# A graph layer on eight cores: last column chunk searched early, own scaling on GpSimd, scales of eight tiles worked out in fours

## Chip, cores and metric

One Trainium2 chip, all 8 of its cores, each with its own part of the work and no traffic between them. The metric is the device time of the slowest core in microseconds, the median of several executions. Engines are named as the profile names them: PE (TensorE), DVE (VectorE), ACT (ScalarE), POOL (GpSimd), SP (SyncE).

## What is computed

With N = 4096 nodes, 256 channels and a random 0/1 matrix `adj` (denser towards small indices):

```python
h = jnp.maximum(_layernorm(x, axis=-1), 0.0)
A = adj + jnp.eye(N)
deg = A.sum(axis=1)
dinv = jnp.where(deg > 0, jax.lax.rsqrt(deg), 0.0)
A = A * dinv[:, None] * dinv[None, :]
R = h[:2048] @ weightr
D = h[2048:] @ weightd
out = A @ jnp.concatenate([R, D], axis=0) + bias
return x + jax.nn.leaky_relu(out, negative_slope=0.01)
```

## The kernel before

A core owns 512 nodes (4 own tiles of 128) and computes their 512 output rows. The other 3584 nodes are 28 tiles (0 to 27), each of 128 nodes. For its 512 rows of `adj` a core holds the transposed columns in `adjT`, loaded by SP in 7 chunks of 4 tiles (1 MB each). To scale another node's features it also needs that node's degree, so the sum of its whole row of `adj` (4096 numbers). It is only needed where the node is connected to one of the core's own nodes: DVE searches a chunk of `adjT` for the largest entry of each node (`find_needed`, L360 to L363), makes a list of row numbers, and POOL fetches only those rows by indirect DMA, 17 KB each (features and `adj` row), tile by tile into a ring of 6 slots (`slots`, RING). A tile lands when all 16 DMA engines have delivered their rows of it. The host deals nodes to partitions (`dealt`, `engine_of`), which spreads the rows over the DMA engines.

The order of work on each engine is written out by hand:

- POOL waits for chunk 4 and then issues tile after tile (L233 to L254); tile t+6 waits until both DVE (`dve_taken`) and ACT (`act_summed`) are done with tile t.
- DVE norms the own rows, searches chunks 0 to 5, then takes tile after tile (`take_tile`): mean and variance, the sum of 1920 columns (L369), the rectified features into `g` (8 buffers, L375), the variance plus epsilon (L379). Between tiles it searches the last chunk (after tile 0), turns degrees into inverses and roots into scales for pairs of tiles (`invert_pair`, `scales_of_pair`), takes the own degrees (after tile 4) and scales the own rows (`scale_own`, L502 to L515, after tile 6).
- ACT sums the other 2176 columns of each tile (`sum_tile`, L266), takes the square roots for a pair (L279), and multiplies a pair's features by their scales (`scale_pair`, L287), for the first twelve tiles four tiles behind. It also copies results out of PSUM: the turned relu of a direct tile (`copy_turned`, L295, four times from tile 10 on, each time two tiles apart), its weighed form (L299) and the row of inverse roots (L323, at tile 9).
- PE adds each scaled tile into `z_ps` (`add_tile`, L606), and between tiles spreads the inverse roots (`spread_dinv`, after tile 3), adds the own tiles (`add_own`, after tiles 4, 6, 16 and 18), and turns and weighs the last four tiles' features, which go another way (`turn_direct`, after tiles 4, 6, 8 and 10; `weigh_direct`).

Tiles 0 to 13 are the first half, 14 to 23 the second; DVE's product for the first half (L526) stands behind its tile 16. Tiles 24 to 27 are the direct ones; the last is fetched in three parts.

Of the kernel before, what the change touches and what calls it, by code (L numbers as in the profile page):

```python
# [11 lines left out]
ALU = mybir.AluOpType  # L12
# [8 lines left out]
OWN_TILES = OWN // P  # L21
# [5 lines left out]
LAST = OTHERS - 1  # L27
DIRECT = tuple(range(OTHERS - 4, OTHERS))
DENSE_TILES = 2
PAIRS = DIRECT[0] // 2  # L30
CHUNK = 4
OTHER_CHUNKS = OTHERS // CHUNK
MASKS_FIRST = 6
NORM_DIRECT_AFTER = 4
OWN_COLUMNS_AFTER = 1
OPEN_AT = 4
RING = 6
BUFS = 8
LAGGING = 6
ACT_COLS = 2176  # L40
LAST_PARTS = [(0, 2048), (2048, 3328), (3328, 4096)]
DIRECT_ACT_COLS = 1536
# [1 line left out]
DEG_ROW_AT = 2  # L44
OWN_DEGREES_AT = 4
OWN_ROOT_AT = 5
SCALE_OWN_AT = 6
DINV_ROW_AT = 9
SPREAD_AFTER = 3
OWN_ADDS_AFTER = (4, 6, 16, 18)  # L50
# [4 lines left out]
EPS = 1e-5  # L55
# [9 lines left out]
def build_program():  # L65
# [15 lines left out]
    with ExitStack() as ctx:  # L81
# [80 lines left out]
        deg_turned = sem("deg_turned")  # L162
        own_inverse_ready = sem("own_inverse_ready")
        own_rooted = sem("own_rooted")
        own_ready = sem("own_ready")
        dinv_diag_ready = sem("dinv_diag_ready")
        dinv_row_made = sem("dinv_row_made")
# [48 lines left out]
        @block.gpsimd  # L216
        def _(pool):
            nc.gpsimd.memset(ones[:], 1.0)
            nc.gpsimd.memset(last_sums[:, 0:1], 1.0)
            nc.gpsimd.memset(ident[:], 0.0).then_inc(pool_step, 1)  # L220
            pool.wait_ge(pool_step, 1)
            nc.gpsimd.affine_select(out=ident[:], in_=ident[:], compare_op=ALU.not_equal, fill=1.0, base=0,
                                    pattern=[[-1, P]], channel_multiplier=1)
            nc.gpsimd.iota(code[:, 0:DIRECT[0]], pattern=[[P, DIRECT[0]]], base=-NONE, channel_multiplier=1,
                           allow_small_or_imprecise_dtypes=True)
            nc.gpsimd.iota(code[:, DIRECT[0]:LAST], pattern=[[P, LAST - DIRECT[0]]], base=-NONE, channel_multiplier=1,
                           allow_small_or_imprecise_dtypes=True)
            nc.gpsimd.iota(code[:, LAST:], pattern=[[0, 1]], base=-NONE, channel_multiplier=1,
                           allow_small_or_imprecise_dtypes=True).then_inc(consts_ready, 1)
            for s in (3, 4, 5):  # L230
                nc.gpsimd.memset(slots[:, s, :], 0.0).then_inc(slot_cleared[s], 1)  # L231

            pool.wait_ge(columns_in[OPEN_AT], 16)  # L233
            for t in range(OTHERS):
                pool.wait_ge(fetch_ready, t + 1)
                if t < RING:
                    pool.wait_ge(slot_cleared[t], 1)
                else:
                    pool.wait_ge(dve_taken, t - RING + 1)
                    pool.wait_ge(act_summed, t - RING + 1)  # L240
                at = bass.IndirectOffsetOnAxis(ap=fetch[:, t:t + 1], axis=0)
                if t < DIRECT[0]:
                    nc.gpsimd.indirect_dma_start(  # L243
                        out=slots[:, t % RING, :], out_offset=None, in_=table[:, :], in_offset=at,
                        bounds_check=DIRECT[0] * P - 1, oob_is_err=False).then_inc(got[t % RING], 16)
                elif t < LAST:
                    nc.gpsimd.indirect_dma_start(  # L247
                        out=slots[:, t % RING, C:ROW], out_offset=None, in_=direct_rows[:, :], in_offset=at,
                        bounds_check=(LAST - DIRECT[0]) * P - 1, oob_is_err=False).then_inc(got[t % RING], 16)
                else:  # L250
                    for n, (a, b) in enumerate(LAST_PARTS):
                        nc.gpsimd.indirect_dma_start(
                            out=slots[:, t % RING, C + a:C + b], out_offset=None, in_=last_parts[n][:, :],
                            in_offset=at, bounds_check=P - 1, oob_is_err=False).then_inc(got_last[n], 16)  # L254

        @block.scalar
        def _(act):
# [23 lines left out]
            def take_pair_roots(u):  # L281
                take_roots(u + 1, 2 * u, 2 * u + 2)

            def scale_pair(u):
                act.wait_ge(c_ready, u + 1)
                for t in (2 * u, 2 * u + 1):
                    nc.scalar.activation(g[:, t % BUFS, :], g[:, t % BUFS, :], ACT.Copy,  # L287
                                         scale=c[:, t:t + 1]).then_inc(g_ready, 1)

            def direct_roots(n):  # L290
                take_roots(PAIRS + n + 1, DIRECT[n], DIRECT[n] + 1)

            def copy_turned(n):
                act.wait_ge(relu_turn_made, n + 1)
# [5 lines left out]

            for t in range(DIRECT[0]):
                sum_tile(t)
                v = t // 2
                if t % 2 == 0:
                    if 0 <= v - 2 < LAGGING:
                        scale_pair(v - 2)
                else:
                    if 0 <= v - 1 <= LAGGING:
                        take_pair_roots(v - 1)
                    if v - 1 == LAGGING:  # L310
                        scale_pair(LAGGING)
                    if v > LAGGING:
                        take_pair_roots(v)
                        scale_pair(v)
# [31 lines left out]
        def _(dve):  # L346
# [34 lines left out]
            def take_tile(t):  # L381
                dve.wait_ge(got[t % RING], arrived(t))
                read = mark(nc.vector.bn_stats(stats[:, t, :], x_rows(t)))  # L383
                sum_columns(t, ACT_COLS, N, sum_dve[:, t:t + 1])
                dve.wait_ge(dve_step, read)
                step(nc.vector.bn_aggr(meanvar[:, t, :], stats[:, t, :]))
                mark(rectify(t))
                add_eps(t).then_inc(dve_taken, 1)

            def invert_degrees(s):  # L390
                step(nc.vector.scalar_tensor_tensor(out=product[:, s], in0=degree[:, s], scalar=FLOOR,
# [4 lines left out]

            def take_degrees(t0, t1):
                s = slice(t0, t1)
                dve.wait_ge(act_summed, t1)
                dve.wait_ge(dve_step, steps[0])  # L400
                step(nc.vector.scalar_tensor_tensor(out=degree[:, s], in0=sum_dve[:, s], scalar=1.0,
# [12 lines left out]
            def invert_pair(u):  # L414
                take_degrees(2 * u, 2 * u + 2)

            def scales_of_pair(u):
                make_scales(u + 1, 2 * u, 2 * u + 2).then_inc(c_ready, 1)

            def norm_direct():  # L420
                dve.wait_ge(x_direct_in, 16)
# [31 lines left out]
            def scale_direct(n):  # L453
                t = DIRECT[n]
                one = slice(t, t + 1)
                dve.wait_ge(rooted, PAIRS + n + 1)
# [39 lines left out]
            def own_degrees():  # L496
                dve.wait_ge(deg_turned, 1)
                step(nc.vector.tensor_scalar(own_in[:, :, 0], deg_ps[:, 0:OWN_TILES], FLOOR, None, ALU.max))
                nc.vector.reciprocal(own_inv[:], own_in[:]).then_inc(own_inverse_ready, 1)
                step(nc.vector.tensor_scalar(own_kept[:], own_in[:, :, 0], FLOOR, None, ALU.is_gt))  # L500

            def scale_own():  # L502
                dve.wait_ge(own_rooted, 1)
                step(nc.vector.tensor_tensor(own_fix[:], own_root[:], own_root[:], ALU.mult))
                step(nc.vector.tensor_tensor(own_fix[:], own_fix[:], own_in[:], ALU.mult))
                step(nc.vector.tensor_scalar(own_fix[:], own_fix[:], -0.5, 1.5, ALU.mult, ALU.add))
                step(nc.vector.tensor_tensor(own_root[:], own_root[:], own_fix[:], ALU.mult))
                step(nc.vector.tensor_tensor(dinv_own[:], own_root[:, :, 0], own_kept[:], ALU.mult))
                step(nc.vector.tensor_tensor(c_own[:], dinv_own[:], own_root[:, :, 1], ALU.mult))
                for o in range(OWN_TILES):  # L510
                    nc.vector.tensor_scalar(dinv_diag[:, o, :], ident[:], dinv_own[:, o:o + 1], None,
                                            ALU.mult).then_inc(dinv_diag_ready, 1)
                for o in range(OWN_TILES):
                    nc.vector.tensor_scalar(g_own[:, o, :], g_own[:, o, :], c_own[:, o:o + 1], None,
                                            ALU.mult).then_inc(own_ready, 1)  # L515

            def take_z(half):
                dve.wait_ge(dinv_row_ready, 1)
# [16 lines left out]
            norm_own()  # L535
            dve.wait_ge(consts_ready, 1)
            add_self_loops()
            for k in range(MASKS_FIRST):
                find_needed(k)
                if k == NORM_DIRECT_AFTER:  # L540
                    norm_direct()

            for t in range(DIRECT[0]):
                take_tile(t)
                if MASKS_FIRST + t < OTHER_CHUNKS:
                    find_needed(MASKS_FIRST + t)
                v = t // 2
                if t % 2 == 0:
                    if 0 <= v - 1 <= LAGGING:
                        invert_pair(v - 1)  # L550
                else:
                    if 0 <= v - 1 <= LAGGING:
                        scales_of_pair(v - 1)
                    if v > LAGGING:
                        invert_pair(v)
                        scales_of_pair(v)
                if t == OWN_DEGREES_AT:
                    own_degrees()
                if t == SCALE_OWN_AT:
                    scale_own()  # L560
                if t == TAKE_FIRST_AT:
                    take_z(0)
                if 0 <= t - SCALE_COLUMNS_AT < len(DIRECT):
# [203 lines left out]
```

## Time and profile before

| | us |
|---|---|
| median of 3 runs | 160.31 |
| lowest and highest run | 158.99, 160.38 |
| the profiled execution's own time | 160.0 |
| its span, first to last instruction, slowest core (core 2) | 158.2 |
| spans of the eight cores | 154.5 to 158.2 |
| DVE, PE, ACT, POOL busy on core 2 | 113.4, 110.4, 86.7, 48.1 |

The profile shows one execution on its slowest core. Times in its rows count from the span's start. A row of the timeline gives start, duration, engine, line of the kernel, operation, output and inputs, the number of instructions merged, and in brackets the idle time of that engine before them and what ended it. The share of DMA is the mean busy share of the core's 16 DMA engines.

### The profile page before, as it was taken

What the parts mean: (1) busy time and instruction counts of PE and PEld (TensorE: products, weight loads), DVE (VectorE), ACT (ScalarE), POOL (GpSimd) and SP (SyncE); (2) the same over time, 40 slices, a digit from 0 to 9 for tenths busy, and PEclk for the clock granted to TensorE, in tenths of its full rate; (3) what the DMA queues carried; (4) which work ended last, traced back from release to release, by engine and by line L of the source; (5) the groups of instructions that cost most, each with busy time, mean ns of one, the idle gap of its engine ahead of it and who ended that gap; (6) DMA issues with size and microseconds to landing.
All of it is one profiled execution on the core that took longest, in us unless ns stands there. A gap on an engine that the chain in (4) does not pass through costs nothing.

```text
span 158.2 us, 1261 instructions; the slowest of 8 cores (154.5 to 158.2 us)
## 1 busy us (share of the span) xinstructions
PE 110.4 (70%) x290; PEld 47.8 (30%) x290; DVE 113.4 (72%) x357; ACT 86.7 (55%) x120; POOL 48.1 (30%) x44
## 2 busy tenths in 40 slices
PE   0001999999923066468899629969999991699970
PEld 0000111211102022224364315343564440248840
DVE  0599988990998483999997165808889826678863
ACT  8993000000858392967998085780779555644740
POOL 8992000770115222206754211220251760000000
PEclk9999999999997559999999986999999999559999
DMA  4999999999999999986999999999999999952003
GB/s 117 243 282 331 333 344 356 327 342 301 350 339 326 326 299 330 352 299 238 332 286 299 304 339 326 357 343 335 343 330 351 331 325 313 339 207 123 12 0 133
DMA packets 6137, 45.74 MB, mean 289 GB/s; under 512 B 2236, under 2 KB 2237, under 8 KB 3063
## 3 DMA queue, kind: packets, MB, share of 16 engines
q0 software_dynamic: 4256, 35.18, 66.3%
q1 hardware_dynamic: 1874, 10.49, 20.8%
q14 instruction: 5, 0.04, 0.1%
q8 instruction: 2, 0.03, 0.1%
HBM read 71.83 MB, written 0.52 MB: 457 GB/s over the span
## 4 chain that ended last, share of the span: by engine, by line
DMA 60%; DVE 13%; ACT 12%; issue 6%; SPq 2%; PE 2%; POOL 2%; POOLq 0%; DVEq 0%
DMA slots<-table,fetch 33%; DMA adjT<-columns 14%; DMA slots<-last,fetch 14%; ACT slots L266 9%; ACT g L287 2%; DVE slots L369 2%; SPq L207 2%; POOL slots L243 1%; PE z_ps L606 1%; DVE own_rows L588 1%; DVE stats L383 1%; DVE g L375 1%; DVE own_rows L591 1%; POOL slots L247 1%; DVE z_sb L526 1%
## 5 line engine op out<-in xcount | busy, mean ns | idle before, releaser
L266 ACT ACTIVATE slots<-slots 128x2176 f32<-128x2176 f32 (+4 forms) x30 | 55.4, 1846 | 46.9 <-DMA slots<-table,fetch 45.5
L606 PE MATMUL z_ps<-adjT,g 128*128 128x512 f32 x96 | 50.4, 670 | 21.5 <-ACT g L287 21.5
L243 POOL DMA_INDIRECT slots<-table,fetch x24 | 27.9, 1164 | 71.5 <-ACT slots L266 36.2
L597 PE MATMUL deg_ps<-adjT,ones 128*1 128x512 f32 x64 | 29.6, 625 | 15.0 <-DMA adjT<-columns 15.0
L369 DVE SCALAR_TENSOR_TENSOR slots<-slots 128x960 f32<-128x960 f32 (+4 forms) x30 | 33.1, 1107 | 0.8 <-DMA slots<-direct_rows,fetch 0.8
L606 PEld LDWEIGHTS z_ps<-adjT,g 128*128 128x128 f32 x96 | 19.7, 215 | 46.2 <-ACT g L287 26.2
L383 DVE BATCH_NORM_STATS2 stats<-slots 128x6 f32<-128x256 f32 x24 | 10.2, 424 | 19.0 <-DMA slots<-table,fetch 19.0
L597 PEld LDWEIGHTS deg_ps<-adjT,ones 128*1 128x1 f32 x64 | 5.5, 87 | 38.2 <-issue 38.2
L360 DVE TENSOR_REDUCE most<-adjT 128x4 f32<-128x2048 f32 x7 | 16.0, 2282 | 1.0 <-DMA adjT<-columns 0.9
L287 ACT ACTIVATE g<-g,c 128x256 f32<-128x256 f32 x24 | 10.8, 497 | 5.0 <-DVE c L411 5.0
L261 ACT ACTIVATE slots<-ones 128x4352 f32<-128x4352 f32 x3 | 11.2, 3812 | 0.0
L231 POOL MEMSET slots<- 128x4352 f32 x3 | 11.0, 3714 | 0.0
L279 ACT ACTIVATE root<-inverse 128x2 f32<-128x2 f32 (+1 forms) x16 | 3.1, 195 | 12.6 <-DVE inverse L394 7.7
L375 DVE TENSOR_SCALAR g<-slots,meanvar 128x256 f32<-128x256 f32 x24 | 8.5, 354 | 0.8
L628 PE MATMUL z_ps<-adjT,own_rows 128*128 128x512 f32 x16 | 7.5, 592 | 0.0
L526 DVE TENSOR_TENSOR z_sb<-z_ps,dinv_row 128x512 f32<-128x512 f32 x4 | 2.7, 689 | 5.5 <-PE z_ps L606 5.5
L247 POOL DMA_INDIRECT slots<-direct_rows,fetch x3 | 4.2, 1398 | 7.8 <-ACT slots L266 7.2
L492 DVE TENSOR_SCALAR own_rows<-xs,meanvar 128x256 f32<-128x256 f32 x4 | 6.5, 1675 | 0.0
L490 DVE TENSOR_SCALAR own_in<-meanvar 128x4 f32<-128x4 f32 x1 | 5.6, 5632 | 0.0
L266 ACT ACTIVATION_READ_ACCUMULATOR slots<-slots 128x1 f32 x30 | 5.6, 186 | 0.0
L663 PE MATMUL list_ps<-w_sb,relu_turned 128*128 128x256 f32 x16 | 4.2, 384 | 1.8 <-ACT relu_turned L295 1.8
L485 DVE BATCH_NORM_STATS2 stats<-xs 128x6 f32<-128x256 f32 x4 | 1.4, 415 | 5.5 <-DMA xs<-x_own 5.5
(81 smaller groups left out, 107.1 us busy)
## 6 DMA issues: line engine op xcount, KB each, us to landing
adjT<-columns SPq DMA_DIRECT2D x7, 1024.0 KB, 18.7
adjT<-own_columns SPq DMA_DIRECT2D x1, 1024.0 KB, 10.2
xs<-x_own SPq DMA_DIRECT2D x1, 512.0 KB, 4.7
direct<-x_direct SPq DMA_DIRECT2D x1, 512.0 KB, 6.9
w_sb<-weights SPq DMA_DIRECT2D x1, 512.0 KB
out<-own_rows SPq DMA_DIRECT2D x2, 256.0 KB, 2.1
slots<-table,fetch POOLq DMA_INDIRECT x24, 19.7
slots<-direct_rows,fetch POOLq DMA_INDIRECT x3, 20.7
```

What stands on the lines that cost most here:

```text
L231: nc.gpsimd.memset(slots[:, s, :], 0.0).then_inc(slot_cleared[s], 1)
L243: nc.gpsimd.indirect_dma_start(out=slots[:, t % RING, :], out_offset=None, in_=table[:, :], in_offset=at, bounds_check=DIRECT[0] * P - 1, ...
L261: nc.scalar.activation(slots[:, s, :], ones[:, 0:1].broadcast_to([P, ROW]), ACT.Copy, scale=0.0).then_inc(slot_cleared[s], 1)
L266: nc.scalar.activation(cols, cols, ACT.Copy, accum_out=total).then_inc(act_summed, 1)
L287: nc.scalar.activation(g[:, t % BUFS, :], g[:, t % BUFS, :], ACT.Copy, scale=c[:, t:t + 1]).then_inc(g_ready, 1)
L360: step(nc.vector.tensor_reduce(most[:, s], adjT[:, s, :], AX_X, ALU.max, apply_absolute_value=True))
L369: return mark(nc.vector.scalar_tensor_tensor(out=left, in0=left, scalar=0.0, in1=right, op0=ALU.add, op1=ALU.add, accum_out=total))
L375: return nc.vector.tensor_scalar(g[:, t % BUFS, :], x_rows(t), meanvar[:, t, 0:1], 0.0, ALU.subtract, ALU.max)
L383: read = mark(nc.vector.bn_stats(stats[:, t, :], x_rows(t)))
L597: ins = pe.matmul(colsum_ps, ones[:, 0:1], adjT[:, t, :], start=(first and t == t0), stop=(last and t == t1 - 1))
L606: ins = pe.matmul(z_ps[:, half, k, :], g[:, t % BUFS, k * P:(k + 1) * P], adjT[:, t, :], start=first, stop=last)
L628: pe.matmul(z_ps[:, o // OWN_HALF, k, :], g_own[:, o, k * P:(k + 1) * P], adjT[:, OTHERS + o, :], start=False, stop=False)
```

## The change

- The search of all seven chunks stands ahead of tile 0; before, chunk 6 came after tile 0.
- `scale_own` moves from DVE (after tile 6) to POOL, behind the issue of tile 11, with a wait for each dependent step.
- Scales are worked out for the groups (0 to 3), (4 to 7) and then pairs as before. The scaling on ACT comes at the tiles of `SCALED_AT`: tiles 0 and 1 at tile 6 (before: 4), 2 and 3 at tile 7 (6), 4 and 5 at tile 10 (8), 6 and 7 at tile 11 (10); the rest as before.
- Epsilon is added once for a group and no longer in each tile, so `dve_taken` is given by the rectifying instruction.

```diff
-PAIRS = DIRECT[0] // 2
-MASKS_FIRST = 6
-LAGGING = 6
+LAG_ENDS = 14
+GROUPS = ((0, 4), (4, 8)) + tuple((t, t + 2) for t in range(8, DIRECT[0], 2))
+SCALED_AT = {6: (0, 1), 7: (2, 3), 10: (4, 5), 11: (6, 7), 12: (8, 9), 14: (10, 11)}
-SCALE_OWN_AT = 6
+SCALE_OWN_AFTER = 11
...
+            def scale_own():
+                pool.wait_ge(own_rooted, 1)
+                step(nc.gpsimd.tensor_tensor(own_fix[:], own_root[:], own_root[:], ALU.mult))
+                step(nc.gpsimd.tensor_tensor(own_fix[:], own_fix[:], own_in[:], ALU.mult))
+                step(nc.gpsimd.tensor_scalar(own_fix[:], own_fix[:], -0.5, 1.5, ALU.mult, ALU.add))
+                step(nc.gpsimd.tensor_tensor(own_root[:], own_root[:], own_fix[:], ALU.mult))
+                pool.wait_ge(own_kept_ready, 1)
+                step(nc.gpsimd.tensor_tensor(dinv_own[:], own_root[:, :, 0], own_kept[:], ALU.mult))
+                step(nc.gpsimd.tensor_tensor(c_own[:], dinv_own[:], own_root[:, :, 1], ALU.mult))
+                for o in range(OWN_TILES):
+                    nc.gpsimd.tensor_scalar(dinv_diag[:, o, :], ident[:], dinv_own[:, o:o + 1], None,
+                                            ALU.mult).then_inc(dinv_diag_ready, 1)
+                for o in range(OWN_TILES):
+                    nc.gpsimd.tensor_scalar(g_own[:, o, :], g_own[:, o, :], c_own[:, o:o + 1], None,
+                                            ALU.mult).then_inc(own_ready, 1)
...
+                if t == SCALE_OWN_AFTER:
+                    scale_own()
...
             for t in range(DIRECT[0]):
                 sum_tile(t)
...
+                for i, (t0, t1) in enumerate(GROUPS):
+                    if t in SCALED_AT and t0 <= SCALED_AT[t][0] < t1:
+                        scale_tiles(i, SCALED_AT[t])
+                    if t1 <= LAG_ENDS and t == t1 + 1:
+                        take_group_roots(i)
+                    if t1 == LAG_ENDS and t == t1 + 1:
+                        scale_tiles(i, (t0, t0 + 1))
+                    if t1 > LAG_ENDS and t == t1 - 1:
+                        take_group_roots(i)
+                        scale_tiles(i, (t0, t0 + 1))
...
-                mark(rectify(t))
-                add_eps(t).then_inc(dve_taken, 1)
+                rectify(t).then_inc(dve_taken, 1)
...
             def take_degrees(t0, t1):
                 s = slice(t0, t1)
+                nc.vector.tensor_scalar(spread[:, s], meanvar[:, s, 1], EPS, None, ALU.add)
...
-            for k in range(MASKS_FIRST):
+            for k in range(OTHER_CHUNKS):
                 find_needed(k)
...
             for t in range(DIRECT[0]):
                 take_tile(t)
-                if MASKS_FIRST + t < OTHER_CHUNKS:
-                    find_needed(MASKS_FIRST + t)
...
+                for i, (t0, t1) in enumerate(GROUPS):
+                    if t1 <= LAG_ENDS and t == t1:
+                        take_degrees(t0, t1)
+                    if t1 <= LAG_ENDS and t == t1 + 1:
+                        scales_of_group(i)
+                    if t1 > LAG_ENDS and t == t1 - 1:
+                        take_degrees(t0, t1)
+                        scales_of_group(i)
...
-                if t == SCALE_OWN_AT:
-                    scale_own()
```

## Rows read from the trace of the kernel before

**Rows 1.** The chain that ended last, page, by engine.

```profile
DMA 60%; DVE 13%; ACT 12%; issue 6%; SPq 2%; PE 2%; POOL 2%; POOLq 0%; DVEq 0%
```

**Rows 2.** Spans and granted TensorE clock of two cores.

```profile
core 2: 158.2 us, clock 0.935
...
core 7: 154.5 us, clock 0.945
```

**Rows 3.** Core 2's windows; the last three columns are PE's clock, DMA share, GB/s.

```profile
72.00:74.00 2.00, 2.00 (x6) 0.80 (x6) 1.82 (x10) 1.10 (x2) 1.37 (x1) 1.00 0.44 183
...
108.00:110.00 2.00, 2.00 (x6) 0.79 (x5) 2.00 (x5) 0.00 (x0) 0.00 (x0) 1.00 1.02 331
...
142.00:144.00 2.00, 2.00 (x10) 1.58 (x9) 1.37 (x8) 0.20 (x1) 0.00 (x0) 1.00 0.38 159
...
146.00:148.00 2.00, 2.00 (x11) 1.75 (x10) 1.58 (x10) 1.58 (x4) 0.00 (x0) 1.00 0.07 29
```

**Rows 4.** The window of 66 to 76 us, core 2, then core 7.

```profile
66.00:76.00 10.00, 8.17 (x23) 3.64 (x22) 9.51 (x39) 7.77 (x12) 4.33 (x3) 1.00 0.83 292
...
66.00:76.00 10.00, 8.25 (x23) 3.66 (x22) 9.57 (x39) 8.70 (x14) 3.91 (x3) 1.00 0.76 271
```

**Rows 5.** POOL's timeline, core 2: the issues of tiles 0, 11, 12, 13 and 17.

```profile
27.76 1.14 POOL L243 DMA_INDIRECT slots<-table,fetch  x1 [14.83 <-DMA adjT<-columns]
...
60.41 0.99 POOL L243 DMA_INDIRECT slots<-table,fetch  x1 [2.28 <-ACT slots L266]
65.75 0.99 POOL L243 DMA_INDIRECT slots<-table,fetch  x1 [4.35 <-ACT slots L266]
71.50 1.88 POOL L243 DMA_INDIRECT slots<-table,fetch  x1 [4.76 <-DVE spread L379]
...
81.80 1.88 POOL L243 DMA_INDIRECT slots<-table,fetch  x1 [1.76 <-DVE spread L379]
```

**Rows 6.** DVE's timeline: tile 0, the last chunk, own scaling's start, tile 7.

```profile
39.78 0.43 DVE L383 BATCH_NORM_STATS2 stats<-slots 128x6 f32<-128x256 f32 x1 [3.72 <-DMA slots<-table,fetch]
...
41.74 2.28 DVE L360 TENSOR_REDUCE most<-adjT 128x4 f32<-128x2048 f32 x1
...
65.52 0.16 DVE L504 TENSOR_TENSOR own_fix<-own_root 128x8 f32<-128x8 f32 x1
...
68.62 0.42 DVE L383 BATCH_NORM_STATS2 stats<-slots 128x6 f32<-128x256 f32 x1
```

**Rows 7.** DVE's timeline: the first half's product.

```profile
107.25 1.29 DVE L526 TENSOR_TENSOR z_sb<-z_ps,dinv_row 128x512 f32<-128x512 f32 x2 [4.54 <-PE z_ps L606]
```

**Rows 8.** ACT's timeline: tiles 7, 9, the first relu copy, tiles 14 and 23.

```profile
65.58 2.00 ACT L266 ACTIVATE slots<-slots 128x2176 f32<-128x2176 f32 x1
...
72.95 2.02 ACT L266 ACTIVATE slots<-slots 128x2176 f32<-128x2176 f32 x1 [0.90 <-DMA slots<-table,fetch]
...
78.33 0.35 ACT L295 COPY relu_turned<-deg_ps 128x256 f32<-128x256 f32 x1
...
91.51 2.02 ACT L266 ACTIVATE slots<-slots 128x2176 f32<-128x2176 f32 x1 [4.55 <-DMA slots<-table,fetch]
...
131.52 2.02 ACT L266 ACTIVATE slots<-slots 128x2176 f32<-128x2176 f32 x1 [2.94 <-DMA slots<-table,fetch]
```

**Rows 9.** PE's timeline: two tiles, an own tile, a turn, a tile after idling.

```profile
65.32 3.70 PE L606 MATMUL z_ps<-adjT,g 128*128 128x512 f32 x8 [3.32 <-ACT g L287]
...
73.53 1.88 PE L628 MATMUL z_ps<-adjT,own_rows 128*128 128x512 f32 x4
75.25 0.61 PE L653 MATMUL deg_ps<-ident,direct 128*128 128x128 f32 x4
...
94.07 3.67 PE L606 MATMUL z_ps<-adjT,g 128*128 128x512 f32 x4 [4.52 <-ACT g L287]
```

**Rows 10.** Early timeline: POOL's select, and a small DVE step beside POOL's memsets.

```profile
1.36 0.28 POOL L222 TENSOR_SCALAR_AFFINE_SELECT ident<-ident 128x128 f32<-128x128 f32 x1 [0.24 <-POOL ident L220]
...
7.33 5.63 DVE L490 TENSOR_SCALAR own_in<-meanvar 128x4 f32<-128x4 f32 x1
```

More of the change, by code:

```diff
@@ L164, in build_program @@
         own_rooted = sem("own_rooted")
+        own_kept_ready = sem("own_kept_ready")
         own_ready = sem("own_ready")
@@ L231, in _, with step @@
                 nc.gpsimd.memset(slots[:, s, :], 0.0).then_inc(slot_cleared[s], 1)
+            steps = [1]
+            def step(ins):
+                ins.then_inc(pool_step, 1)
+                steps[0] += 1
+                pool.wait_ge(pool_step, steps[0])
+            def scale_own():
[13 more added lines that the diff above has]
+                                            ALU.mult).then_inc(own_ready, 1)
             pool.wait_ge(columns_in[OPEN_AT], 16)
@@ L279, in take_roots, with take_group_roots, scale_tiles @@
                 nc.scalar.activation(root[:, t0:t1], inverse[:, t0:t1], ACT.Sqrt).then_inc(rooted, 1)
[L281 to L286, printed above, removed]
+            def take_group_roots(i):
+                take_roots(i + 1, *GROUPS[i])
+            def scale_tiles(i, tiles):
+                act.wait_ge(c_ready, i + 1)
+                for t in tiles:
                     nc.scalar.activation(g[:, t % BUFS, :], g[:, t % BUFS, :], ACT.Copy,
@@ L290, in direct_roots @@
             def direct_roots(n):
-                take_roots(PAIRS + n + 1, DIRECT[n], DIRECT[n] + 1)
+                take_roots(len(GROUPS) + n + 1, DIRECT[n], DIRECT[n] + 1)
             def copy_turned(n):
@@ L302, in _ @@
                 sum_tile(t)
[L303 to L314, printed above, removed]
+                for i, (t0, t1) in enumerate(GROUPS):
[8 more added lines that the diff above has]
+                        scale_tiles(i, (t0, t0 + 1))
                 if t == DEG_ROW_AT:
@@ L412, in make_scales, with scales_of_group @@
                                                       op0=ALU.add, op1=ALU.mult)
[L414 to L418, printed above, removed]
+            def scales_of_group(i):
+                make_scales(i + 1, *GROUPS[i]).then_inc(c_ready, 1)
             def norm_direct():
@@ L455, in scale_direct @@
                 one = slice(t, t + 1)
-                dve.wait_ge(rooted, PAIRS + n + 1)
+                dve.wait_ge(rooted, len(GROUPS) + n + 1)
                 step(nc.vector.tensor_scalar(square[:, one], root[:, one], root[:, one], product[:, one], ALU.mult,
@@ L499, in own_degrees @@
                 nc.vector.reciprocal(own_inv[:], own_in[:]).then_inc(own_inverse_ready, 1)
[L500 to L515, printed above, removed]
+                nc.vector.tensor_scalar(own_kept[:], own_in[:, :, 0], FLOOR, None, ALU.is_gt).then_inc(own_kept_ready, 1)
             def take_z(half):
@@ L544, in _ @@
                 take_tile(t)
-                if MASKS_FIRST + t < OTHER_CHUNKS:
-                    find_needed(MASKS_FIRST + t)
[L547 to L556, printed above, removed]
+                for i, (t0, t1) in enumerate(GROUPS):
[6 more added lines that the diff above has]
+                        scales_of_group(i)
                 if t == OWN_DEGREES_AT:
                     own_degrees()
-                if t == SCALE_OWN_AT:
-                    scale_own()
                 if t == TAKE_FIRST_AT:
```

## Prediction

> **What bounds the kernel now.** I read the chain of work that ended last first: 60% of the span is DMA, most of it fetches of table rows, and neither DVE nor ACT holds over 13% [rows 1]. Then the spans by core: the time is that of core 2, 158.2 us, 3.7 us behind core 7 [rows 2]. Then the windows of core 2. In steady state its 16 DMA engines are all busy, about 331 GB/s. Two stretches are not: 72 to 74 us, share 0.44, and the tail, 0.38 at 142 to 144 us and 0.07 at 146 to 148 us [rows 3]. The tail says that the engines don't end together: one or a few work on alone for some 8 us. The first stretch is what the change can fill: 66 to 76 us reads 0.83 [rows 4], 1.7 us of idle, averaged over the engines.
>
> Where it comes from is in the queues. GpSimd issues tile 12 at 65.75 us and tile 13 only at 71.50 us, released by DVE [rows 5]. Tile 7 had landed, for ACT sums it from 65.58 us [rows 8], but DVE spent 65.52 to 68.62 us, 3.1 us, on scaling the core's own rows [rows 6].
>
> What matters is which engines starved. ACT gets tile 9 at 72.95 us, after waiting for its DMA [rows 8]. So while over half of the engines had already worked off tile 12 and stood idle, at least one was still three tiles behind, with tiles 10 to 12 in its queue. A tile lands when its last engine is done, so this laggard sets the landings, and it never starved. Counting from the reference's inputs, placed by the kernel's own dealt and engine_of: on core 2 the fullest engine fetches 142 rows, the next 134, the mean is 128; of the first 13 tiles the same engine has 56, the most, the mean being 47. (The count alone doesn't order the cores: core 3 also has one with 142.) So I take the engine that was late at 73 us to be the one that is alone at 147 us. A second view agrees: core 7 starved more in 66 to 76 us (share 0.76, 2.4 us idle) [rows 4] and ended first [rows 2].
>
> **The change part by part.**
>
> The last chunk searched ahead of tile 0. It removes the 2.28 us reduction and two small steps, some 2.7 us, from between tiles 0 and 1 on DVE, and puts them where DVE now waits 3.72 us for tile 0 [rows 6]. GpSimd, which opens on chunk 4, starts at 27.76 us [rows 5], and a chunk is 1 MB, 3.1 us at 331 GB/s, so chunk 6 is there by about 34 us and the search ends near 38.8 us, 1.0 us before the tile. On a core whose chunk is over 1 us later it delays DVE's first tile a little, not ACT's. Tiles 7 and 8 are issued up to 2.2 us earlier, into queues that are full then: 0.
>
> Own scaling on GpSimd. DVE is rid of 3.1 us and tile 7 ends there at about 67.4 us instead of 70.6, so that ACT's 67.7 us releases its slot. GpSimd gains 14 instructions behind the issue of tile 11 (60.41 to 61.40 us) and ahead of that of tile 12. No GpSimd arithmetic stands in the trace; the nearest row is the 128x128 select, 0.28 us with 0.24 us of wait for its predecessor [rows 10]. Six dependent steps at 0.4 to 0.5 us, four 128x128 at 0.25, four 128x256 at 0.45: about 5 us, to 66.4 us. Below, no less than DVE's 3.1 us; above, 5 us plus what a fetch issue loses now and then, 1.88 us against 0.99 [rows 5], for four of the eight larger ones: 8.6 us. (That GpSimd and DVE can shut each other out is seen early: a 128x4 step of DVE lasted 5.63 us beside GpSimd's memsets [rows 10].) Tile 12 is then issued at 67.1 us (65.2 to 70.6) instead of 65.75, tile 13 at 68.4 instead of 71.50. The laggard needs tile 12 only after 72.95 us: 0. The Trainium skill, GPSIMD Engine Reference (Engine selection), speaks against this part: elementwise work belongs on VectorE, GpSimd being about twice as slow with two inputs. By that the block would be an estimated 6.2 us, tile 12 would go out at 68.3 us, and the sum would be the same; no run so far shows it.
>
> Scales four tiles at a time. Removed are one of two square-root groups for tiles 0 to 3 and for 4 to 7, with their seven small DVE steps of about 0.16 us [rows 6]; the epsilon step leaves each tile and comes once for a group. All of it lies beside DMA: 0. But the scaling moves later: tiles 0 and 1 from ACT's tile 4 to tile 6, tiles 4 and 5 from tile 8 to tile 10. That adds a wait. After scaling tiles 4 and 5, ACT copies the turned relu, which TensorE makes only after adding tile 4 and one own tile. Before, tile 4 had long been added, and ACT did this copy at 78.33 us without a wait [rows 8]. Now: TensorE gets tile 0 where it now gets tile 2, at 65.3 us, after a long idle, so at its lower clock (a tile's four matmuls 3.67 us against 1.88 [rows 9]), then three tiles and the spread at full clock: 3.7 + 3 x 1.8 + 1.0, to 75.4 us. ACT copies the row to 75.9, sums tile 10 to 77.9, and scales to 78.8 us. TensorE adds tile 4 from 78.4, the own tile, and turns: 1.7 + 1.7 + 0.6 [rows 9], to 82.5 us. ACT waits about 3.8 us. Queued behind it are the sums of tiles 11 and 12, their scalings, and the square roots for which DVE waits at its tile 11. A second wait of 2 us follows at tile 12 (tile 6, another own tile, the weighing, the turn). So tile 11 ends on ACT at 85.0, tile 12 at 87.9, tile 13 at 92.9 us, and with 0.9 us from release to issue that of tile 17 moves from 81.80 us [rows 5] to 85.9, and those of 18 and 19 by 5 and 6 us. Then ACT catches up, since it waits 4.55 us for tile 14 now [rows 8]: by tile 15 it is level again, and DVE's first-half product moves from 107.25 [rows 7] to about 107.5 us. The cover is the laggard's queue: at 85.9 us it still has tile 14 (landed 91.51 us [rows 8]), 15 and 16, 10 us or more at the 5 us that a tile takes it. Light engines may starve again for a while: the idle is moved, not removed. Cost 0; with the cover gone up to 6 us.
>
> The sum is 160.0 (the profiled execution, span 158.2 and 1.8 around it) + 0 + 0 + 0 = 160.0 us; the median shown, 160.31, is 0.2% above that one. A part of its own: while the light engines were idle at 72 to 74 us, the busy ones moved 183 / (0.44 x 16) = 26 GB/s each against 21 in steady state [rows 3], so the laggard gained from the gap, some 0.5 us. Filled, that is lost, and given back in a longer tail.
>
> **The rivals.**
>
> Every starved microsecond counts. If the cores were bound by the 16 engines' total, filling the gap saves up to 1.7 us: 158.3 us, or about 159 if tiles 17 to 19 starve half of it again. For it: issues of GpSimd lie on the chain [rows 1], and the bandwidth is partly shared. Against: tile 9's landing, and the tail.
>
> The issue waits on GpSimd (slower). Place: the issue of tile 12 behind the 14 instructions. It decides when the block ends later than about 75 us, when the laggard has tile 11 nearly done (ACT takes it right behind the copy of 78.33 us, without a wait [rows 8]): 14 us, 1 us an instruction. At the 0.99 us of a fetch issue [rows 5] plus the 0.24 us of a step it would take 17 us, and tile 12 would come about 4 us late for the laggard: 164 us. For it: these are first uses of such instructions on GpSimd. Against: the select's 0.28 us.
>
> The wait at tile 10 runs on to the end (slower). TensorE idles 3.0 us before tile 4; an idle of 3.32 us left its clock, one of 4.52 us cost it [rows 9]. If it falls, or the second wait is longer, the first-half product slips. ACT's 2.94 us of idle before tile 23 [rows 8] swallows that much; a slip of 5 us leaves 2: 162 us.
>
> The change doing nothing of what it says (DVE held up by GpSimd as long as it is relieved) gives 160.0 as well.
>
> **How the numbers follow.** No change, at 160.0: 0.74. The first rival: 0.15, of which 0.1 over 1% faster. GpSimd's issue 0.05 and the wait at tile 10 0.06, both over 1% slower. That makes 0.11 faster (0.01 of it from the forecast's own spread), 0.78 within 1%, 0.11 slower. 1%, 1.6 us, is about what a measurement of this kernel tells from no change, its three runs lying 158.99 to 160.38. The forecast's own spread is that of the runs with the 0.5 us, 159.0 to 161.0; the range reaches down to the first rival and up to the smaller slips of the last, 158.0 to 161.8, leaving out about 0.12 in all.
>
> **What would show it.** Right: DVE free of the own block and tile 13 issued near 68 us; the share at 72 to 74 us near 1; ACT waiting some 4 us for TensorE before a relu copy near 79 us, and tiles 17 to 19 issued 4 to 6 us later; lower shares near 86 to 92 us; the last part landing near 146 to 148 us as before. Wrong: a last landing over 1.6 us earlier though the tail still shows lone engines (the laggard had starved after all), or tile 12 issued after 75 us.

## The result, and the profile after

The changed kernel takes 163.88 us (median of 10 runs, 162.31 to 166.34) against 159.92 (10 runs of the kernel before, 158.99 to 161.45): 1.0232 times, interval 1.0177 to 1.0287. Times are medians of all executions; ratios and their intervals leave out the executions that fell into a slower state of the chip, so a ratio can differ a little from that of the two medians. The forecast was 160.0 us and no change; the kernel is 2.3% slower, so the prediction was wrong. The profiled execution took 163.34 us. In it a core's span grew by 0.3 us on core 2, the slowest before, and by 2.0 to 5.4 us on the others; the slowest is now core 6. The 0.3 us is not typical of core 2: in the other executions of the changed kernel its span was 159.6 to 162.8 us. Cores of the changed kernel, span and TensorE's granted clock, to be read beside [rows 2]; core 6 had 156.1 us before:

```profile
core 2: 158.5 us, clock 0.910
...
core 6: 161.5 us, clock 0.914
core 7: 158.6 us, clock 0.914
```

The chain that ended last, by engine, answers to [rows 1]. DVE's 13% have gone to PE and ACT. Two experiments below have the same waits of ACT for PE and lose nothing, so these shares are not where the time went.

```profile
DMA 62%; ACT 14%; PE 13%; DVE 4%; issue 3%; SPq 2%; POOLq 0%; DVEq 0%
```

GpSimd's timeline on core 6 shows it, to be read beside [rows 5]: the issue of tile 11, the first of six small steps, the four scaled identities and the four own tiles, each merged, and then the issues of tiles 12 and 13.

```profile
63.11 0.99 POOL L267 DMA_INDIRECT slots<-table,fetch  x1 [3.44 <-ACT slots L292]
64.12 0.38 POOL L243 TENSOR_TENSOR own_fix<-own_root 128x8 f32<-128x8 f32 x1
...
66.01 3.33 POOL L251 TENSOR_SCALAR dinv_diag<-ident,dinv_own 128x128 f32<-128x128 f32 x4
69.33 5.32 POOL L254 TENSOR_SCALAR own_rows<-own_rows,c_own 128x256 f32<-128x256 f32 x4
74.81 1.09 POOL L267 DMA_INDIRECT slots<-table,fetch  x1 [0.16 <-issue]
76.21 1.14 POOL L267 DMA_INDIRECT slots<-table,fetch  x1 [0.31 <-issue]
```

The block lasts from 64.12 to 74.65 us, 10.5 us. Tile 12 is issued at 74.81 us; on this core before it was 65.41:

```profile
65.41 0.99 POOL L243 DMA_INDIRECT slots<-table,fetch  x1 [1.63 <-DVE spread L379]
```

Behind the block nothing holds the issues back (idle 0.3 us): five tiles whose slots were free by then go out 1.3 to 1.4 us apart. Over the eight cores the block took 9.1 to 10.7 us, and tile 12 was issued 5.6 to 9.4 us later than before, at 69.8 to 74.8 us. Put in the order of this delay, the eight cores stand in the order of their spans' growth: 5.6 us on core 2, with 0.3 us of growth, up to 9.4 us on core 6, with 5.4 us.

The windows of the changed kernel (length, busy time and instructions of PE, PEld, DVE, ACT, POOL, then PE's clock, DMA share, GB/s), first 66 to 76 us on cores 2, 6 and 7, beside [rows 4], then two stretches of 2 us on core 6:

```profile
66.00:76.00 10.00, 8.70 (x18) 3.48 (x16) 8.24 (x28) 7.61 (x11) 9.23 (x9) 0.88 0.63 217
...
66.00:76.00 10.00, 9.26 (x18) 3.50 (x17) 7.95 (x25) 7.93 (x11) 9.73 (x9) 0.85 0.31 116
66.00:76.00 10.00, 9.22 (x17) 3.55 (x15) 9.01 (x31) 6.50 (x11) 9.57 (x10) 0.80 0.34 116
...
70.00:72.00 2.00, 2.00 (x6) 0.90 (x5) 1.93 (x8) 1.81 (x2) 2.00 (x3) 1.00 0.13 52
72.00:74.00 2.00, 2.00 (x6) 0.95 (x5) 1.90 (x8) 1.71 (x1) 2.00 (x3) 1.00 0.06 26
```

Instead of filling the gap, the change deepened it. On core 6 the 0.31 compares with 0.71 before. From 72 to 74 us a share of 0.06 is one engine of 16. The mean share of the eight cores in 66 to 76 us, by eight such rows, went from 0.855 to 0.57: 2.9 us more of idle in these 10 us, and the time grew by 3.7 us (0.0232 x 159.92).

What became of it is seen at the end. Core 6 at 142 to 148 us, first of the kernel before, then of the changed one:

```profile
142.00:144.00 2.00, 2.00 (x11) 1.77 (x10) 1.82 (x7) 1.44 (x2) 0.00 (x0) 1.00 0.32 132
144.00:146.00 2.00, 1.74 (x9) 1.18 (x7) 0.89 (x6) 1.57 (x4) 0.00 (x0) 1.00 0.14 59
146.00:148.00 2.00, 1.01 (x5) 0.94 (x6) 1.75 (x10) 1.43 (x4) 0.00 (x0) 1.00 0.01 3
```

```profile
142.00:144.00 2.00, 2.00 (x9) 1.33 (x7) 2.00 (x4) 1.46 (x2) 0.00 (x0) 1.00 0.77 286
144.00:146.00 2.00, 1.96 (x9) 1.76 (x10) 1.70 (x9) 0.20 (x1) 0.00 (x0) 1.00 0.50 202
146.00:148.00 2.00, 2.00 (x11) 1.77 (x10) 1.02 (x2) 0.68 (x1) 0.00 (x0) 1.00 0.25 103
```

At 142 to 144 us five engines' worth were still busy before, twelve after: the engines end later, and more of them together. The trace also has the times at which a tile's sixteen parts, one for each DMA engine, landed. On core 6 fifteen parts of tile 12 were in by 73.8 us before and the last at 79.5; in the changed kernel fifteen were in by 82.2 us and the last at 82.9. Tile 13 was complete at 81.2 us before and at 87.3 after, 6.1 us later, and the last part of tile 27 at 146.8 and 152.2, 5.4 us later, which is the growth of the span. So the loss is there by tile 13.

ACT's and PE's timelines of the changed kernel, core 6, answer to [rows 8, 9]: ACT now waits 5.53 us ahead of the first copy of a turned relu, since PE adds tile 4 only from 78.33 us.

```profile
84.21 0.37 ACT L321 COPY relu_turned<-deg_ps 128x256 f32<-128x256 f32 x1 [5.53 <-PE deg_ps L653]
...
91.64 0.37 ACT L325 COPY direct<-list_ps 128x256 f32<-128x256 f32 x1 [1.37 <-PE list_ps L663]
```

```profile
78.33 2.86 PE L606 MATMUL z_ps<-adjT,g 128*128 128x512 f32 x4 [3.08 <-ACT g L313]
80.98 2.75 PE L628 MATMUL z_ps<-adjT,own_rows 128*128 128x512 f32 x4
```

### The profile page after: what moved, and what is told of

It reads as the page before. It is cut to its first block, busy times and chain, and to the rows that moved or that the text cites. A ratio compares the mean times of both kernels' runs of the same rounds, so it can differ in the third digit from the quotient of the medians.

```text
span 161.5 us, 1229 instructions; the slowest of 8 cores (157.7 to 161.5 us)
## 1 busy us (share of the span) xinstructions
PE 109.3 (68%) x290; PEld 47.9 (30%) x290; DVE 107.7 (67%) x315; ACT 87.0 (54%) x118; POOL 53.6 (33%) x58
## 4 chain that ended last, share of the span: by engine, by line
DMA 62%; ACT 14%; PE 13%; DVE 4%; issue 3%; SPq 2%; POOLq 0%; DVEq 0%
DMA slots<-table,fetch 34%; DMA slots<-last,fetch 14%; DMA adjT<-columns 14%; ACT slots L292 11%; PE z_ps L606 8%; PE z_ps L628 3%; SPq L208 2%; ACT g L313 1%; DVE own_rows L588 1%; DVE own_rows L591 1%; ACT relu_turned L321 1%; PE deg_ps L653 1%; PE list_ps L622 1%; PE list_ps L663 1%; DVE direct L483 1%
## 5 line engine op out<-in xcount | busy, mean ns | idle before, releaser
L606 PE MATMUL z_ps<-adjT,g 128*128 128x512 f32 x96 | 47.9, 646 | 23.4 <-ACT g L313 23.4
L267 POOL DMA_INDIRECT slots<-table,fetch x24 | 24.3, 1012 | 65.9 <-ACT slots L292 38.1
L597 PE MATMUL deg_ps<-adjT,ones 128*1 128x512 f32 x64 | 29.0, 616 | 15.0 <-DMA adjT<-columns 15.0
L606 PEld LDWEIGHTS z_ps<-adjT,g 128*128 128x128 f32 x96 | 19.0, 205 | 46.5 <-ACT g L313 26.2
L432 DVE TENSOR_TENSOR square<-root 128x2 f32<-128x2 f32 (+1 forms) x10 | 1.6, 161 | 12.0 <-ACT root L305 12.0
L628 PE MATMUL z_ps<-adjT,own_rows 128*128 128x512 f32 x16 | 8.4, 650 | 0.0
L305 ACT ACTIVATE root<-inverse 128x2 f32<-128x2 f32 (+2 forms) x14 | 2.8, 197 | 10.3 <-DVE inverse L417 7.3
L672 PE MATMUL y_ps<-direct,adjT 128*128 128x256 f32 x16 | 4.3, 389 | 3.6 <-DVE direct L483 3.6
L271 POOL DMA_INDIRECT slots<-direct_rows,fetch x3 | 3.5, 1170 | 7.8 <-ACT slots L292 7.1
```

What stands on the lines that cost most here:

```text
L267: nc.gpsimd.indirect_dma_start(out=slots[:, t % RING, :], out_offset=None, in_=table[:, :], in_offset=at, bounds_check=DIRECT[0] * P - 1, ...
L597: ins = pe.matmul(colsum_ps, ones[:, 0:1], adjT[:, t, :], start=(first and t == t0), stop=(last and t == t1 - 1))
L606: ins = pe.matmul(z_ps[:, half, k, :], g[:, t % BUFS, k * P:(k + 1) * P], adjT[:, t, :], start=first, stop=last)
L628: pe.matmul(z_ps[:, o // OWN_HALF, k, :], g_own[:, o, k * P:(k + 1) * P], adjT[:, OTHERS + o, :], start=False, stop=False)
```

## The experiments

Three theories stood. Theory 1: tiles 12 to 14 are issued late behind GpSimd's block, and the DMA engines starve. Theory 2: ACT's new waits for TensorE, which the scales in fours bring, cost the time. Theory 3: GpSimd's arithmetic costs by itself, beside DVE, whenever it is done. Every kernel ran beside the kernel before on the same chip. That one lay between 157.3 and 158.0 us in these sets, so only ratios are compared. "Share" is the mean over the eight cores of the DMA share in 66 to 76 us, in the one execution of each kernel that was profiled.

**1. own_on_dve**: the changed kernel, with the own scaling back on DVE (its 14 instructions as before, behind tile 6).

```diff
-SCALE_OWN_AFTER = 11
+SCALE_OWN_AT = 6
...
-                if t == SCALE_OWN_AFTER:
-                    scale_own()
...
+                if t == SCALE_OWN_AT:
+                    scale_own()
```

> The changed kernel with the own scaling back on DVE after tile 6; the early chunk and the groups of four stay. Theory 1 (the 10.5 us block on GpSimd holds up the issue of tiles 12 to 14 and the DMA engines run dry): 159 to 161 us, ratio to the kernel before 0.995 to 1.005, DMA share of 66 to 76 us back above 0.75 on every core, although ACT still waits 4 to 6 us for TensorE before its first relu copy. Theory 2 (that wait on ACT is what costs): 163 to 164 us, ratio about 1.02.

Measured: 157.24 us, 0.995 (0.989 to 1.001), share 0.93. The loss is gone, though ACT still waits for TensorE, 5.53 us on core 6, as in the changed kernel, and 3.83 us on core 2:

```profile
80.85 0.37 ACT L295 COPY relu_turned<-deg_ps 128x256 f32<-128x256 f32 x1 [3.83 <-PE deg_ps L644]
```

Theory 2 falls.

**2. own_on_pool_alone**: the kernel before, with this one move alone (the diff of run 1, reversed).

> The kernel before with nothing changed but the own scaling, which moves to GpSimd behind the issue of tile 11. Theory 1: 163 to 164 us, ratio 1.02, tile 12 issued near 75 us on the slowest core, DMA share of 66 to 76 us below 0.7. Theory 2: 160 us, ratio 1.00, as no wait on ACT before the relu copy is added.

Measured: 162.07 us, 1.0266 (1.0191 to 1.0341), share 0.45. The whole loss by one part. GpSimd's timeline on the slowest core, 5:

```profile
59.38 1.88 POOL L267 DMA_INDIRECT slots<-table,fetch  x1 [2.09 <-DVE spread L405]
...
63.01 3.30 POOL L251 TENSOR_SCALAR dinv_diag<-ident,dinv_own 128x128 f32<-128x128 f32 x4
66.30 5.62 POOL L254 TENSOR_SCALAR own_rows<-own_rows,c_own 128x256 f32<-128x256 f32 x4
72.08 2.00 POOL L267 DMA_INDIRECT slots<-table,fetch  x1 [0.17 <-issue]
```

The block is 10.6 us here (61.28 to 71.92), and tile 12 is issued 12.7 us behind tile 11.

**3. fours_alone**: the kernel before with the scales in fours alone (run 1, and the last chunk searched after tile 0 again).

```diff
-            for k in range(OTHER_CHUNKS):
+            for k in range(OTHER_CHUNKS - 1):
...
+                if t == 0:
+                    find_needed(OTHER_CHUNKS - 1)
```

> The kernel before with the groups of four and the epsilon step alone (own scaling on DVE, last chunk after tile 0). Theory 1: 160 us, ratio 0.995 to 1.005, with ACT's wait of some 4 us before the first relu copy and tiles 17 to 19 issued some 4 us later. Theory 2: 163 to 164 us.

Measured: 157.05 us, 0.9964 (0.9901 to 1.0026), share 0.91, ACT's wait 3.83 us again.

**4. chunk_alone**: the kernel before with the early chunk alone.

```diff
-            for k in range(MASKS_FIRST):
+            for k in range(OTHER_CHUNKS):
...
-                if MASKS_FIRST + t < OTHER_CHUNKS:
-                    find_needed(MASKS_FIRST + t)
```

> The kernel before with the last chunk searched ahead of tile 0 and nothing else. Both theories: 160 us, ratio 0.995 to 1.005; tile 7 issued 2 us earlier, into queues that are full.

Measured: 157.78 us, 1.0025 (0.9962 to 1.0087), share 0.81. Neither of these two parts costs anything.

**5. pool_in_pieces**: the kernel before, own scaling on GpSimd, but only the six small steps behind tile 11; the eight larger instructions stand behind the issues of tiles 12 to 17.

```diff
+OWN_PIECES = {12: (0, 1), 13: (2, 3), 14: (4,), 15: (5,), 16: (6,), 17: (7,)}
...
                if t == SCALE_OWN_AFTER:
                    scale_own()
+                for p in OWN_PIECES.get(t, ()):
+                    own_piece(p)
```

> The kernel before with the own scaling on GpSimd, as in the run before that moved it alone, but cut up: the six small steps behind the issue of tile 11, two of the diagonal instructions each behind tiles 12 and 13, one of the row instructions each behind tiles 14 to 17. The same work for GpSimd in another place of its queue. Theory 1 (the queue: what stands ahead of the issue of tile 12 counts): ratio 0.99 to 1.00 to the kernel before, tile 12 issued within 2 us of the release of its slot, DMA share of 66 to 76 us above 0.8. Theory 3 (the work itself costs, by shutting DVE out or by slowing the issues, wherever it stands): ratio 1.015 or more.

Measured: 157.68 us, 0.9968 (0.9922 to 1.0014), share 0.94. GpSimd does all the arithmetic, only the six small steps of it (1.9 us in the changed kernel) ahead of tile 12, and nothing is lost: theory 3 falls.

**6. changed_in_pieces**: the changed kernel with the same pieces.

> The changed kernel with the same cut: every part of the change is there, but at most two of GpSimd's larger instructions stand between two issues. Theory 1: ratio 0.985 to 1.00, the wait of ACT for TensorE before the first relu copy still 4 to 6 us. Theory 3: 1.015 or more.

Measured: 157.49 us, 0.9982 (0.9937 to 1.0026), share 0.91. Its GpSimd timeline on core 6, from the issue of tile 11 to that of tile 13:

```profile
63.16 0.99 POOL L271 DMA_INDIRECT slots<-table,fetch  x1 [3.24 <-ACT slots L298]
...
66.66 1.81 POOL L271 DMA_INDIRECT slots<-table,fetch  x1 [0.80 <-POOL c_own L250]
68.52 2.06 POOL L254 TENSOR_SCALAR dinv_diag<-ident,dinv_own 128x128 f32<-128x128 f32 x2
70.75 1.07 POOL L271 DMA_INDIRECT slots<-table,fetch  x1 [0.17 <-issue]
```

Tile 12 goes out 8.2 us earlier than in the changed kernel, with the same instructions on the same engine in another order.

**7. block_of_half**: the changed kernel with the four own tiles scaled on DVE, behind its tile 8; GpSimd keeps the six steps and the four scaled identities. That is a block of the size that the prediction had priced.

```diff
+SCALE_ROWS_AT = 8
...
-                for o in range(OWN_TILES):
-                    nc.gpsimd.tensor_scalar(g_own[:, o, :], g_own[:, o, :], c_own[:, o:o + 1], None,
-                                            ALU.mult).then_inc(own_ready, 1)
...
+                if t == SCALE_ROWS_AT:
+                    scale_own_rows()
```

> The changed kernel with the four row instructions back on DVE (behind its tile 8); GpSimd keeps the six steps and the four diagonal instructions, some 5 us ahead of tile 12, which is the size that the prediction gave the whole block. If only the size was off: ratio 0.99 to 1.00 and tile 12 issued near 67 to 70 us. If the laggard's cover doesn't hold even for that: 1.005 to 1.015.

Measured: 158.52 us, 1.0028 (0.9986 to 1.007), share 0.90. On core 2 the block is 5.8 us (61.42 to 67.26):

```profile
60.42 0.98 POOL L265 DMA_INDIRECT slots<-table,fetch  x1 [2.88 <-ACT slots L290]
...
64.10 3.16 POOL L252 TENSOR_SCALAR dinv_diag<-ident,dinv_own 128x128 f32<-128x128 f32 x4
67.42 1.09 POOL L265 DMA_INDIRECT slots<-table,fetch  x1 [0.16 <-issue]
```

Over the cores tile 12 goes out at 65.2 to 68.6 us. With 5.8 us in place of 10 the time doesn't change.

**8. issue_held**: the kernel before, all arithmetic in its old place, but GpSimd's issue of tile 12 waits until ACT has summed ten tiles instead of seven.

```diff
-                    pool.wait_ge(act_summed, t - RING + 1)
+                    pool.wait_ge(act_summed, 10 if t == 12 else t - RING + 1)
```

> The kernel before, its own scaling on DVE as it was, with one wait made longer: GpSimd issues tile 12 only when ACT has summed tile 9 (near 75 us) instead of tile 6. No arithmetic is added to GpSimd. Theory 1 (the late issue alone is the cost): tile 12 issued near 76 us on the slowest cores, DMA share of 66 to 76 us below 0.7, ratio 1.015 to 1.03, as the changed kernel. Theory 3 (GpSimd's arithmetic beside DVE costs something of its own): 1.01 or less.

Measured: 163.3 us, 1.0374 (1.03 to 1.0449), share 0.37. GpSimd's timeline and the window of 66 to 76 us on the slowest core, 0:

```profile
60.40 1.88 POOL L243 DMA_INDIRECT slots<-table,fetch  x1 [2.13 <-DVE spread L379]
73.87 0.99 POOL L243 DMA_INDIRECT slots<-table,fetch  x1 [11.59 <-ACT slots L266]
...
66.00:76.00 10.00, 6.92 (x16) 3.05 (x15) 8.92 (x33) 7.46 (x9) 1.83 (x2) 0.83 0.32 122
```

The late issue alone, with no GpSimd arithmetic anywhere, costs as much and more: theory 1 is shown from both sides. It came out above what was expected; DVE still has the own block to do here, and tile 12 goes out later than in run 2 on seven of the eight cores, by up to 3.7 us, and which of the two adds more isn't told apart.

**9. later_turns**: run 1 with the four turns on TensorE put two tiles later, to take ACT's wait away.

```diff
-TURN_AFTER = 4
+TURN_AFTER = 6
```

> The changed kernel with the own scaling on DVE, as in the first run of these, and the turned relu made and copied two tiles later (after tiles 6, 8, 10 and 12 on TensorE, at tiles 12, 14, 16 and 18 on ACT). Theory 1: ACT's wait before its first relu copy falls from some 5 us to 1 or 2, tiles 17 to 19 are issued earlier, and the time hardly moves: ratio 0.985 to 1.00. Theory 2 (that wait is worth over 1%): 0.98 or less.

Measured: 162.18 us, 1.0202 (1.0129 to 1.0275), share 0.92. A miss: the time became longer. ACT's wait fell from 5.46 us in run 1 to 2.52 on core 0, the slowest, and from 5.53 to 5.00 on core 6, but rose from 3.83 to 5.00 on core 2. On core 0 the fourth weighing now stands behind tile 14 on TensorE and waits for a copy that ACT makes only at its tile 18:

```profile
116.54 2.04 PE L654 MATMUL list_ps<-w_sb,relu_turned 128*128 128x256 f32 x4 [6.67 <-ACT relu_turned L295]
...
145.03 1.03 PE L663 MATMUL y_ps<-direct,adjT 128*128 128x256 f32 x4
```

From there TensorE has no pause up to the direct tiles, which it reaches at 145.03 us; in run 1 it reached them at 136.23 us on this core. TensorE's granted clock in 100 to 120 us was 0.74 to 0.83 over the eight cores, and 1.00 in run 1. So the run is confounded and says nothing of ACT's wait. It shows that starving in 66 to 76 us isn't the only way to lose 2%.

**10. own_adds_later** (12 executions): run 1 with two own tiles added one tile later, another way to a shorter wait.

```diff
-OWN_ADDS_AFTER = (4, 6, 16, 18)
+OWN_ADDS_AFTER = (5, 7, 16, 18)
```

> The changed kernel with the own scaling on DVE (the first of the runs before) and TensorE adding its first two own tiles after tiles 5 and 7 instead of 4 and 6, so that the turn for ACT's first relu copy comes one own tile (1.7 to 2.8 us) sooner. Theory 1: ACT's wait before that copy falls from some 5 us to 3 or less, tiles 17 to 19 go out some 2 us earlier, and the time moves by at most 0.5%: ratio to the kernel before 0.985 to 1.00. Theory 2 (ACT's wait is worth something that the others hide): 0.985 or less.

Measured: 156.66 us, 0.9932 (0.9895 to 0.9969), share 0.90, ACT's wait on core 2 3.09 us instead of 3.83.

**11. pieces_adds_later** (12 executions): run 6 with the same edit.

> All of the change, with GpSimd's block in pieces between the issues, and the two own tiles added later on TensorE. Theory 1: as the changed kernel in pieces, 0.985 to 1.00; if starved time counts in full, the filled stretch of 66 to 76 us and the shorter wait of ACT give 0.985 to 0.992.

Measured: 156.26 us, 0.9935 (0.9897 to 0.9972), share 0.95.

**12. pieces_and_chunk** (12 executions): run 5 with the early chunk, scales in pairs as before.

> The kernel before with the own scaling on GpSimd in pieces and the last chunk searched early, pairs as before, so without the wait of ACT that the groups of four add. Theory 1: 0.985 to 1.00. If starved time counts in full (DMA share of 66 to 76 us from about 0.86 to 0.95, 0.9 us): 0.99 to 0.995.

Measured: 156.14 us, 0.9932 (0.9902 to 0.9963), share 0.93. The last three are faster than the kernel before by 0.7%, and so than the changed kernel too; the intervals don't tell them apart.

All runs side by side. Idle is (0.855 - share) x 10 us, against the kernel before; time is (ratio - 1) times the time of the kernel before in its set.

| kernel | share | more idle, us | ratio | more time, us |
|---|---|---|---|---|
| issue_held | 0.37 | +4.9 | 1.037 | +5.9 |
| own_on_pool_alone | 0.45 | +4.1 | 1.027 | +4.2 |
| changed kernel | 0.57 | +2.9 | 1.023 | +3.7 |
| chunk_alone | 0.81 | +0.5 | 1.003 | +0.4 |
| block_of_half | 0.90 | -0.5 | 1.003 | +0.4 |
| own_on_dve | 0.93 | -0.8 | 0.995 | -0.8 |
| pieces_and_chunk | 0.93 | -0.8 | 0.993 | -1.1 |
| pieces_adds_later | 0.95 | -1.0 | 0.994 | -1.0 |

Fours_alone, pool_in_pieces, changed_in_pieces and own_adds_later (0.90 to 0.94, 0.993 to 0.998) lie among the lower rows; later_turns is the one outside. Where the engines starve more than before by 2.9 us or over, a microsecond of idle costs 1.0 to 1.3 us.

## Why the prediction was wrong

**The step that failed: the size of GpSimd's block.** The prediction put it at 5 us, "six dependent steps at 0.4 to 0.5 us, four 128x128 at 0.25, four 128x256 at 0.45", and at 8.6 us at most. (Its own terms add up to 5.2 to 5.8 us.) Measured: 10.5 us on core 6, 9.8 on core 2. Term by term, the rows of the two lines on core 6 (minimum, median and maximum in ns):

```profile
L251 POOL TENSOR_SCALAR dinv_diag<-ident,dinv_own x4: 596/619/1546, 66.0 to 68.8; 128x128 f32<-128x128 f32 x4
L254 POOL TENSOR_SCALAR own_rows<-own_rows,c_own x4: 915/1342/1773, 69.3 to 72.9; 128x256 f32<-128x256 f32 x4
```

The six small steps took 1.9 us where 2.4 to 3 stood: 0.20 us each (0.38 the first on this core), and the later ones 0.28 us apart. The four identities took 3.33 us in place of 1.0, the four own tiles 5.32 in place of 1.8. The price came from the select [rows 10], which is of the identities' size but no multiplication by a value of each partition. Undisturbed the eight would be an estimated 4 x 0.60 + 4 x 0.92 = 6.1 us, from the shortest of each, and the block 8.0; the other 2.5 us are collisions (below). DVE did the block in 3.1 us [rows 6]. The Trainium skill, GPSIMD Engine Reference (Engine selection), calls GpSimd about twice as slow as VectorE for elementwise work with two inputs, and roughly at line rate with one. The eight larger instructions have one tensor as input and took 0.60 and 0.92 us undisturbed, where DVE took 0.28 and 0.35 us on core 2 before, which is 2.1 and 2.6 times faster:

```profile
L511 DVE TENSOR_SCALAR dinv_diag<-ident,dinv_own x4: 278/280/285, 66.8 to 67.4; 128x128 f32<-128x128 f32 x4
L514 DVE TENSOR_SCALAR own_rows<-own_rows,c_own x4: 349/349/349, 67.6 to 68.4; 128x256 f32<-128x256 f32 x4
```

So here GpSimd was slower with one input too, and the measurement decides. The whole block was 2.6 times DVE's without collisions and 3.4 times with them, and the prediction's 6.2 us by the factor of two was too short as well.

**The deciding point was wrong too.** The rival "the issue waits on GpSimd" is what happened, with its place and its sign. It was put at 164 us, and the time came to 163.9; that is luck, since the 164 stood for a block of 17 us. It had a chance of 0.05, since it was to decide only when the block ends later than 75 us. The block ended at 74.65 us on core 6 and 71.2 us on core 2, and tile 12 was issued before 75 us on all eight cores, so neither sign of being wrong that the prediction had named appeared. "The laggard needs tile 12 only after 72.95 us: 0" held on core 2, from whose counts it had been worked out, in the profiled execution alone: tile 12 went out at 71.36 us there, 5.6 us later than before, and the span grew by 0.3 us. In the other executions core 2 took 159.6 us or more. In own_on_pool_alone its span grew by 1.1 us (medians) where the others' grew by 2.9 to 6.0, so a part of the cover was there. In issue_held core 2 issued tile 12 at 74.00 us and had 160.7 us, where the kernel before had 153.3 to 156.3 on it in that set.

The landings show how long the cover was. On core 6 before, the last part of tile 12 came 5.7 us behind the fifteenth, that of tile 13 1.9 us and that of tile 14 0.7 us: the laggard was level with the others by 86 us, and tile 12 went out 9.4 us late. In the changed kernel the lead of 5.7 us was down to 0.7 at tile 12. From 72 to 74 us one engine was still busy (share 0.06), so the laggard itself hardly starved; the other fifteen lost their whole lead and became as late as it was. Even on core 2 before, the last part of tile 20 landed at 115.0 us and the one ahead of it at 114.9, so the lateness at 73 us didn't last to the end there either, as the prediction had taken it to; whether the engine alone at 147 us is the same one, the landings don't say. A laggard covers the others up to their lead over it and no further, and that lead should have been read on every core, not on the slowest alone. How the loss divides between the fifteen's lateness and the laggard's own lower speed in company wasn't measured.

**What held.** With a block of 5.8 us the time is unchanged (block_of_half), so the forecast's zero for the own scaling holds at the size that it had priced. The early chunk: DVE's search of it ended at 39.2 us on core 6, 0.7 us ahead of tile 0, and chunk_alone shows no cost. The scales in fours: a wait of about 3.8 us was forecast, 3.83 us stands in fours_alone and 5.53 in the changed kernel; the second of 2 us was 1.37. Tile 17 on core 2, forecast for 85.9 us, was issued at 85.49 in fours_alone and at 86.91 in the changed kernel, and the first-half product of [rows 7], forecast near 107.5, came at 106.71 and 108.12 us. Their cost of 0 is shown by fours_alone. The longer wait goes with TensorE's clock: in the changed kernel TensorE idled 3.08 us ahead of tile 4 and lost its clock, where the idle of 3.32 us in [rows 9], and the same 3.08 us on core 2 of fours_alone, had kept it. Four matmuls took 2.86 us (1.98 in fours_alone), and the granted clock of the window from 80 to 82 us is 0.50, the lower of its two levels (1.2 of 2.4 GHz):

```profile
80.00:82.00 2.00, 2.00 (x4) 0.84 (x3) 0.00 (x0) 0.00 (x0) 0.99 (x1) 0.50 1.10 287
```

That was the start of the third rival, "the wait at tile 10 runs on to the end". It did not run on: runs 1 and 3 have such waits and no loss.

**The first rival was underrated.** "Every starved microsecond counts" had 0.15. It described the slope where the engines starve more: 1.0 to 1.3 us per us. Where the gap is filled, 0.7% came back in three runs, 1.1 us of the 1.7 us at stake; in the other five filled runs (ratios 0.995 to 1.003) the difference isn't clear of the noise. Against it stood the tail and the half microsecond that the busy engines were to gain from the gap. The table shows that this gain doesn't make up for the loss.

## What to carry to other kernels

Before arithmetic is put ahead of DMA issues on the same engine, price it by rows of that very instruction on that engine, and ask how late the next issue may be on every core; the order (issue first, arithmetic in the gaps behind) decided 2.5% here. An engine that is late covers a delay of the others only up to their lead over it, so a gap in the middle is free only while it is shorter than that lead, and the lead is to be read tile by tile. A chain of waits that names two engines is no proof of where the time went: runs 1 and 3 had the waits and not the loss.

## What the runs showed of the hardware

GpSimd's multiplication by one value per partition took 0.60 us for 128x128 and 0.92 us for 128x256 when alone; dependent steps of 128x8 and 128x4 went at intervals of some 0.28 us. Beside DVE's column sums the larger ones became longer. DVE's sums on core 6 (start, duration) are

```profile
66.55 1.14 DVE L393 SCALAR_TENSOR_TENSOR slots<-slots 128x960 f32<-128x960 f32 x1
...
70.04 1.14 DVE L393 SCALAR_TENSOR_TENSOR slots<-slots 128x960 f32<-128x960 f32 x1
...
72.72 1.14 DVE L393 SCALAR_TENSOR_TENSOR slots<-slots 128x960 f32<-128x960 f32 x1
```

and the GpSimd instructions that started within 0.2 us behind them, at 66.61, 70.23 and 72.88 us, lasted 1.55, 1.77 and 1.77 us, some 0.9 us more than when alone. Each ended within 0.15 us of the end of DVE's sum plus its own undisturbed duration (72.72 + 1.14 + 0.92 = 74.78 us; the block ended at 74.65). DVE's 1.14 us stayed as they were. The Trainium skill, SBUF — State Buffer (SBUF: two separate sides), says that an operation of VectorE with two SBUF inputs and one of GpSimd that reads SBUF exclude each other for a whole instruction, whichever begins first. Where DVE's sum began first the trace agrees, with 0.9 us for one meeting. In the other order no wait is seen here: a small step of DVE with two inputs (128x4, L417) that began at 72.26 us, by the spans inside GpSimd's instruction from 71.98 to 72.89 us, took 0.20 us.

A DMA engine working alone moved 26 GB/s (72 to 74 us, core 6), one in full company 331 / 16 = 21 [rows 3].
